# Graph layers on 3,125 nodes: counts built ahead of their groups, last chunks summed in freed banks, last steps reordered

### What does this kernel compute?

```python
e = (edge_feat @ We1 + be1) @ We2 + be2
msg = relu(e + x[src])
pooled = segment_sum(msg, dst)
h = (1 + eps) * x + pooled
h = bn(relu(bn(h @ Wm1 + bm1)) @ Wm2 + bm2)
x1 = layernorm(x + h)
out1 = x1 @ W1.T + b1
aggr = segment_sum(x1[src], dst)
out = layernorm(x1 + out1 + aggr @ W2.T + b2)
```

### Which lines change?

Counts: every fourth slot from 8 on builds the counts of two groups, twenty times, so that they come to run twenty groups ahead and end at slot 84; `mv` gets a second buffer. Pairs of the last two chunks (5 and 6) are then summed in banks 2 and 3, which the counts used, straight into the accumulators. A pair may be summed when its source block is done and its destination's counts are in, up to four slots before the destination's own rows are; `evict` comes later to match. The last group is added, passed through relu and summed tile by tile, and its last gather takes only the rows that exist. The steps of the last two blocks are written out in a new order, the bias matmuls go ahead of the data matmuls, and the outputs come in the order 5, 0, 1, 2, 3, 4, 6. The scratch for the gathers' descriptors is set to 8,192 bytes.

```diff
         self.d0, self.d1 = min(d for d, _ in pairs), max(d for d, _ in pairs) + 1
+        if slot is not None:
+            self.evict_slot = min(max(slot + 1, NODE_SLOT[self.d1 - 1] + READY), GROUPS)
         assert sorted({d for d, _ in pairs}) == list(range(self.d0, self.d1))
...
 FILL = 36
 LEAST = 12
+LATER = 4
...
+EXTRA_FROM, EXTRA_EACH, EXTRAS = 8, 4, 20
...
+def counted_in():
+
+    found, at = [], 0
+    for u in range(GROUPS):
+        n = 2 if u >= EXTRA_FROM and (u - EXTRA_FROM) % EXTRA_EACH == 0 and u < EXTRA_FROM + EXTRAS * EXTRA_EACH else 1
+        found.append(list(range(at, min(at + n, GROUPS))))
+        at = min(at + n, GROUPS)
+    return found
+
+
+COUNTED = counted_in()
+COUNT_SLOT = {v: u for u, vs in enumerate(COUNTED) for v in vs}
+HOLD_FROM = COUNT_SLOT[GROUPS - 1] + 1
+HELD = (5, 6)
...
     for u in range(GROUPS):
         room = FILL
-        while room >= PARTS:
+        held = sorted(((d, b) for d, b in left if d // ZONES in HELD and u >= HOLD_FROM
+                       and NODE_SLOT[b] + READY <= u), key=lambda p: p[::-1])[:room // PARTS]
+        fill[u] += [(None, pair) for pair in held]
+        left -= set(held)
+        room -= PARTS * len(held)
+        while room >= PARTS and u < GROUPS - 1:
             if not todo:
-                if len(sums) >= 2 and u < sums[-2].end_slot + 2:
-                    break
-                there = {c: sorted((d, b) for d, b in left if d in zones(c)
-                                   and max(NODE_SLOT[d], NODE_SLOT[b]) + READY <= u) for c in range(CHUNKS)}
+                there = {c: sorted((d, b) for d, b in left if d in zones(c) and c not in HELD
+                                   and NODE_SLOT[b] + READY <= u and NODE_SLOT[d] + READY <= u + 1 + LATER
+                                   and COUNT_SLOT[last_group(d)] < u) for c in range(CHUNKS)}
                 c = max(there, key=lambda c: len(there[c]))
-                if len(there[c]) < LEAST:
+                if len(there[c]) < LEAST or len(sums) >= 2 and u < sums[-2].evict_slot + 1:
                     break
                 now, todo = Sum(len(sums), c, there[c]), list(there[c])
                 sums.append(now)
...
     if todo:
-        now.end(now.pairs[:-len(todo)], GROUPS - 1)
+        now.end(now.pairs[:-len(todo)], GROUPS - 2)
...
-    EVICT.setdefault(min(s.end_slot + 1, GROUPS), []).append(s)
+    EVICT.setdefault(s.evict_slot, []).append(s)
...
         for c, b in itertools.product(range(CHUNKS - 1), range(BLOCKS)):
-            if (b, c) in taken or any((d, b) in LEFT for d in zones(c)):
+            if c in HELD or (b, c) in taken or any((d, b) in LEFT for d in zones(c)):
                 continue
...
-RING_END = (FAR - 2) // RING * RING
+RING_END = (COUNT_SLOT[FAR] - 2) // RING * RING
...
-        WORK = 6656
+        WORK = 6656 + GROUP * CCOLS // 2
...
-        mv = edge.take(GROUP * CCOLS // 2, F16).rearrange("p (j c) -> p j c", j=GROUP)
+        mv = edge.take(GROUP * CCOLS, F16).rearrange("p (g j c) -> p g j c", g=2, j=GROUP)
...
-        ACC_BANK = [4, 5, 6, 7, 2, 0, 1]
+        ACC_BANK = [4, 5, 6, 7, 0, 2, 3]
...
         def node_banks(q):
-            return (bank(6), bank(7)) if q < BLOCKS - 1 else (bank(2), bank(3))
+            return (bank(6), bank(7)) if q < BLOCKS - 1 else (bank(0), bank(1))
...
-        def node_y(pe, q):
+        def node_y(pe, q, parts=True):
             _, psY = node_banks(q)
-            pe.wait_ge(r_done, q + 1)
             if 0 < q < BLOCKS - 1:
                 pe.wait_ge(res_done, q)
+                if parts:
+                    pe.wait_ge(rest_done, q)
+            nc.tensor.matmul(psY[:, 0:D], brow[:, 3, :], brow[:, 0, :], start=True, stop=False)
+            pe.wait_ge(r_done, q + 1)
             for h in range(HALVES):
-                nc.tensor.matmul(psY[:, 0:D], rT[:, h, :], wm2[:, h, :], start=(h == 0), stop=False)
-            nc.tensor.matmul(psY[:, 0:D], brow[:, 2, :], brow[:, 0, :], start=False, stop=True).then_inc(y_done, 1)
+                mm = nc.tensor.matmul(psY[:, 0:D], rT[:, h, :], wm2[:, h, :], start=False, stop=(h == HALVES - 1))
+            mm.then_inc(y_done, 1)
...
         def node_out1(pe, q, parts=True):
             _, psY = node_banks(q)
-            pe.wait_ge(x1T_done, q + 1)
             if q:
                 pe.wait_ge(res_done, q)
                 if parts:
                     pe.wait_ge(rest_done, q)
-            nc.tensor.matmul(psY[:, D:3 * D], x1T[:, :], w12T, start=True, stop=False)
-            nc.tensor.matmul(psY[:, D:2 * D], brow[:, 2, :], brow[:, 1, :], start=False, stop=True).then_inc(o1_done, 1)
+            pe.wait_ge(y_sb, q + 1)
+            nc.tensor.matmul(psY[:, D:3 * D], brow[:, 3, :], brow[:, 1:3, :].rearrange("p k d -> p (k d)"), start=True, stop=False)
+            pe.wait_ge(x1T_done, q + 1)
+            nc.tensor.matmul(psY[:, D:3 * D], x1T[:, :], w12T, start=False, stop=True).then_inc(o1_done, 1)
...
         def gather(pool, u):
             for j in range(GROUP):
                 t = u * GROUP + j
-                pool.indirect_dma_start(gathered_tile(u, j), None, x, bass.IndirectOffsetOnAxis(idx[:, t:t + 1], 0))\
-                    .then_inc(gathered[u % RING], 16)
+                n = min(P, EDGES - t * P)
+                pool.indirect_dma_start(gathered_tile(u, j)[0:n, :], None, x,
+                                        bass.IndirectOffsetOnAxis(idx[0:n, t:t + 1], 0))\
+                    .then_inc(gathered[u % RING] if u < GROUPS - 1 else end_rows[j], 16)
...
+        def free(pe, c):
+
+            if c < 2:
+                pe.wait_ge(evicted[c], sum(s.bank == c for s in SUMS))
+            elif c == 2:
+                pe.wait_ge(x1T_done, BLOCKS - 1)
+            elif c == 3:
+                pe.wait_ge(res_done, BLOCKS - 1)
+                pe.wait_ge(rest_done, BLOCKS - 1)
+            elif c == 4:
+                pe.wait_ge(x1T_done, BLOCKS)
+            else:
+                pe.wait_ge(copied, TILES)
...
                 pe.wait_ge(od_done, v + 1)
                 if v:
                     pe.wait_ge(added, v)
-                pe.wait_ge(msg_done, v + 1)
+                if v < GROUPS - 1:
+                    pe.wait_ge(msg_done, v + 1)
                 for j in range(GROUP):
+                    if v == GROUPS - 1:
+                        pe.wait_ge(end_msg, j + 1)
                     mm = nc.tensor.matmul(psP, gathered_tile(v, j), od[:, v % 2, j, :],
                                           start=(j == 0), stop=(j == GROUP - 1))
                 mm.then_inc(p_done, 1)
...
             def fill(u):
                 for s, (d, b) in FILLERS[u]:
+                    if s is None:
+                        pe.wait_ge(lo_done, b + 1)
+                        add_pairs(pe, [(d, b)])
+                        continue
...
             for u in range(GROUPS):
-                counts(u, (0, 1))
+                for v in COUNTED[u][:1]:
+                    counts(v, (0, 1))
                 if u:
                     sums(u - 1)
-                counts(u, (2, 3))
+                for v in COUNTED[u][:1]:
+                    counts(v, (2, 3))
                 node_pe_counts(pe, u)
+                for v in COUNTED[u][1:]:
+                    counts(v, (0, 1))
+                    counts(v, (2, 3))
                 if u + 1 < GROUPS:
                     features(u + 1)
                 fill(u)
...
             for s in EVICT.get(u, []):
                 dve.wait_ge(sum_mm, s.index + 1)
+                dve.wait_ge(res_done, s.d1)
...
                 for j in range(GROUP):
                     t = v * GROUP + j
-                    if v:
-                        dve.wait_ge(mv_used, t - GROUP + 1)
-                    nc.vector.tensor_scalar(mv[:, j, :], iota[:, 0:CCOLS], m_key[:, t:t + 1],
+                    if v >= 2:
+                        dve.wait_ge(mv_used, t - 2 * GROUP + 1)
+                    nc.vector.tensor_scalar(mv[:, k, j, :], iota[:, 0:CCOLS], m_key[:, t:t + 1],
...
             for u in range(GROUPS):
...
                 if u == GROUPS - 1:
                     add(u - 1)
                 dve.wait_ge(e_done, u + 1)
-                dve.wait_ge(gathered[u % RING], 16 * GROUP * (u // RING + 1))
-                nc.vector.tensor_tensor(gathered_rows(u), psE.rearrange("p (b e) -> p b e", b=2),
-                                        gathered_rows(u), ALU.add).then_inc(sum_done, 1)
+                if u < GROUPS - 1:
+                    dve.wait_ge(gathered[u % RING], 16 * GROUP * (u // RING + 1))
+                    nc.vector.tensor_tensor(gathered_rows(u), psE.rearrange("p (b e) -> p b e", b=2),
+                                            gathered_rows(u), ALU.add).then_inc(sum_done, 1)
+                else:
+                    for j in range(GROUP):
+                        dve.wait_ge(end_rows[j], 16)
+                        nc.vector.tensor_tensor(gathered_tile(u, j), psE[:, j * D:(j + 1) * D], gathered_tile(u, j),
```

(191 more changed lines are left out.)

14 lines of the change are left out of this document (8 added, 6 removed).

### Where does the old version spend its time?

One profiled execution on the slowest core, in us unless ns is written; L12 is line 12 of the kernel. 1 busy time (PEld: TensorE's weight loads), 2 busy tenths in 40 slices (PEclk: granted clock), 3 DMA queues, 4 the chain that ended last, 5 costly groups with the idle time before them and its releaser, 6 DMA issues.

```text
span 584.5 us, 14427 instructions
## 1 busy us (share of the span) xinstructions
PE 492.3 (84%) x4288; PEld 395.4 (68%) x4288; DVE 407.1 (70%) x1712; ACT 327.8 (56%) x814; POOL 409.6 (70%) x423
## 2 busy tenths in 40 slices
PE   1299999998998888787877998898998988988991
PEld 0167677776776676566755876685777876867891
DVE  4697767768778867577776677767667777676353
ACT  1276666647656656455655565555555656564325
POOL 6777777777777777777777777777777777776000
PEclk9999999999567885598987888986987997899996
DMA  7623332333323332232333333232332333332003
GB/s 240 160 76 93 77 87 77 87 79 87 93 75 84 82 87 70 78 92 70 88 82 84 81 86 79 76 86 72 79 90 74 85 81 79 86 79 60 1 20 93
DMA packets 74337, 49.05 MB, mean 84 GB/s; under 512 B 53464, under 2 KB 67214, under 8 KB 74126
## 3 DMA queue, kind: packets, MB, share of 16 engines
q0 software_dynamic: 13312, 27.29, 16.6%
q1 hardware_dynamic: 60941, 20.77, 14.4%
HBM read 36.18 MB, written 1.60 MB: 65 GB/s over the span
## 4 chain that ended last, share of the span: by engine, by line
POOL 46%; PE 23%; issue 17%; DVE 8%; DMA 2%; ACT 1%; SPq 1%; DVEq 0%; ACTq 0%
POOL work L776 43%; PE ps L832 6%; PE ps L810 6%; PE ps L847 4%; POOL AT L776 3%; DVE work L909 2%; PE ps L567 1%; DMA work<-in_x,idx 1%; PE ps L822 1%; PE ps L636 1%; PE ps L587 1%; DMA bases<-in_first 1%; DVE work L941 1%; DVE work L899 1%; ACT work L1125 1%
## 5 line engine op out<-in xcount | busy, mean ns | idle before, releaser
L776 POOL DMA_INDIRECT work<-in_x,idx x336 | 329.7, 981 | 103.6 <-issue 101.5
L965 ACT CAST AT<-ps 128x350 f32 x416 | 197.0, 474 | 101.2 <-PE ps L850 63.6
L847 PE MATMUL ps<-work 128*128 128x350 f16 x416 | 141.2, 381 | 18.8 <-ACT AT L965 10.8
L909 DVE TENSOR_SCALAR work<-work 128x350 f16<-128x350 f16 x416 | 109.4, 319 | 22.4 <-PE ps L847 22.0
L832 PE MATMUL ps<-work 128*128 128x39 f32 x672 | 111.3, 323 | 7.2 <-issue 7.1
L832 PEld LDWEIGHTS ps<-work 128*128 128x128 f32 x672 | 104.0, 236 | 16.8 <-issue 11.2
L810 PE MATMUL ps<-AT 128*128 128x128 bf16 (+1 forms) x1575 | 111.5, 232 | 0.0
L941 DVE TENSOR_TENSOR work<-ps,work 128x512 f32<-128x512 f32 x84 | 57.9, 689 | 72.4 <-DMA work<-in_x,idx 72.1
L810 PEld LDWEIGHTS ps<-AT 128*128 128x128 f16 (+1 forms) x1575 | 103.2, 106 | 0.5
L847 PEld LDWEIGHTS ps<-work 128*128 128x128 f16 x416 | 55.9, 134 | 60.9 <-ACT AT L965 33.5
L776 POOL DMA_INDIRECT AT<-in_x,idx x80 | 78.9, 986 | 24.4 <-issue 23.8
(11 more groups left out here) (118 smaller groups left out, 463.8 us busy)
## 6 DMA issues: line engine op xcount, KB each, us to landing
work<-work SPq DMA_DIRECT2D x312, 32.0 KB
work<-in_x,idx POOLq DMA_INDIRECT x336
work<-in_efT SPq DMA_DIRECT2D x52, 64.0 KB
hT<-in_xT SPq DMA_DIRECT2D x1, 1600.0 KB, 11.3
xb<-in_x SPq DMA_DIRECT2D x25, 64.0 KB, 2.3
out<-work SPq DMA_DIRECT2D x6, 256.0 KB
AT<-in_x,idx POOLq DMA_INDIRECT x80
AT<-in_rows SPq DMA_DIRECT2D x1, 512.0 KB, 4.0
```

What stands on the lines that cost most here:

```text
L776: pool.indirect_dma_start(gathered_tile(u, j), None, x, bass.IndirectOffsetOnAxis(idx[:, t:t + 1], 0))\
L847: nc.tensor.matmul(psA[j % 2], own[j], mv[:, j, :], start=True, stop=False, skip_group_check=True).then_inc(mv_used, 1)
L909: nc.vector.tensor_scalar(mv[:, j, :], iota[:, 0:CCOLS], m_key[:, t:t + 1], None, ALU.is_equal).then_inc(mv_done, 1)
L965: nc.scalar.copy(AT[:, :, bass.ds(base[j], CWIN)], psA[j % 2].rearrange("p (a w) -> p a w", w=CWIN)).then_inc(copied, 1)
```

### What were the times without the change?

| | |
|---|---|
| time, median of 3 runs | 588.3 us (587.02 to 590.31) |
| time of the profiled execution | 586.26 us |
| its span | 584.5 us |
| mean granted clock of TensorE | 0.869 |
| TensorE matmuls busy | 492.3 us (84%) |
| VectorE busy | 407.1 us (70%) |
| ScalarE busy | 327.8 us (56%) |
| GpSimd busy | 409.6 us (70%) |
| moved by DMA | 49.05 MB |

### What did the forecast say?

The prediction took GpSimd's gathers to bound the loop, with a tail paced by the output fronts: 588.3 - 10.5 (shorter tail) + 2 (stalled gathers) is about 580 us, range 572 to 591.

### What happened to the run time?

Run time went up by 5.8%.

| | before | after |
|---|---|---|
| time, median | 588.0 us | 621.7 us |
| ratio of the two, 95% interval | | 1.058 (1.054 to 1.062) |
| time of the profiled execution | 586.26 us | 621.52 us |
| its span | 584.5 us | 619.7 us |
| end of the last gather | 538.4 us | 582.1 us |

The loop lost 43.7 us and the tail gained 8.5; the spans differ by 35.2.

What follows compares the result with a forecast made beforehand.

Steps and rivals of the forecast that it cites:

- the tail: After the loop: earlier parts and fewer matmuls start the output fronts sooner; span ends near 574, 10.5 us earlier.
- the loop over the groups: Loop over 104 groups: paced by GpSimd's gathers, about 5.1 us a group; the change keeps them, so no gain.
- the twenty extra groups of counts: Loop, one per four slots: TensorE falls behind by about 10 us until slot 28.
- the ring of gather buffers: Loop, eight buffers, later four: absorbs most of TensorE's lag; 2 us of stalled gathers charged.
- The price: Early loop: each extra count group takes about 2.4 us of TensorE and as much of the others.
- Its way to the slower side: Loop: full TensorE never catches up, shorter ring and halved scratch stall GpSimd, 15 us lost; about 593 us; slower 0.17.
- The first output front: Tail: held chunk 5 comes first, its front starting near 551.2, with the last block's parts ready near 550.3.
- the chain of the last block: Tail: by tiles and reordered, the last block's parts are ready some 4 us earlier, near 550.3.
- the 190 of the forecast: Tail: about 80 pairs left instead of 137, 16 into gaps, so about 190 matmuls or 11 us follow.
- the fronts: Tail: output fronts come every 1.9 us and, not TensorE, set the pace, with 22.8 us behind the first.

### Why was the prediction wrong?

The prediction said 580 us, in a range of 572 to 591; the kernel took 621.7. It had the loop over the groups bound by the gathers, which it was before: of the chain of waits from 180 to 480 us the gathers and the gaps between them made over nine tenths. It said that the twenty extra groups of counts would put TensorE some 10 us behind and that the ring of gather buffers would absorb all but 2 us. **This is the step that failed.** The last gather ended at 582.1 us instead of 538.4: 43.7 us lost, not 2.

**The main cause** is that the extra counts are tied to ScalarE's copies through the two PSUM banks that they share, at a place where TensorE's features, products and group sum stand behind them. TensorE may not start an extra count before ScalarE has emptied a bank, ScalarE's copies stand behind its relu, and the relu waits for VectorE's add. In one extra slot TensorE stood 2.9 us for that and went on at the pace of the copies; in all 14 extra slots with a wait of over 1 us it started 0.25 us behind the end of ScalarE's copy. Over the kernel its idle time before the 350-column count matmuls rose from 18.8 to 59.5 us. Slots 8 to 84 (a slot is one pass of the loop), in which the extra counts run, took 434 us instead of 382. Idle work that only imitates this, put into the kernel before, gave 437 us for these slots and a time of 638.2 us (ratio 1.091).

**The price was sought in the wrong quantity.** The prediction took the busy time of the extra matmuls, 2.4 us a slot, as what TensorE would fall behind. TensorE's share alone, added to the kernel before as idle work just ahead of the group's sum with nothing tied to it, left the time where it was (584.3 us, ratio 1.002). The share of all three engines without the ties made 596.6 us (1.022), with these slots at 395 us, 13 us longer. The other 39 of the 52 us are, by difference, the ties and the place; tying and moving the same idle work added 42 us. Part of that is slower matmuls: for the same work TensorE was busy 380.8 us in these slots when tied and 350.5 when loose, at a granted clock of 0.79 and 0.76.

**The ring does not absorb a lasting deficit.** It hid the lag until 188 us; from then on GpSimd stopped 25 times, 56.8 us in all. Between its stops GpSimd has only the gap of 0.3 us behind each gather, so nothing made them good. The longest, 11.8 us, came where the ring shrinks from eight buffers to four; by then the slots were already 16.9 us late. The shorter ring set when GpSimd stopped first, but it is not the reason for the loss: the tied idle work ran with eight buffers for eight groups more and stopped 19.5 us at their end, and with the shorter ring but no extra counts, GpSimd waited 1.8 us and its last gather ended at 538.6 us.

**Rivals of the prediction.** Its way to the slower side was 593 us, from 15 us lost in the loop: TensorE, already nearly full, does not catch up, and the shorter ring and the halved scratch for gather descriptors stall GpSimd. A loss in the loop came, 43.7 us and not 15, but not because TensorE was full: in the stretch from 100 to 120 us it was busy 15.5 us against 19.1 before. The scratch cost nothing that shows: a gather took 965 ns against 981, and its gap stayed 0.3 us.

**The tail was nearly right.** Predicted was a gain of 10.5 us, measured 8.5, counted from the last gather to the end. The first output front starts 0.9 us after the last block's parts instead of 7.5, as was said. The mis-sized term is the chain of the last block: forecast 4 us shorter, measured 1.7. A likely reason, which no run tests, is that the sum of the group before stood behind 36 products until 584.05 us, and VectorE adds the last group's tiles only behind that sum. Behind the parts stood 225 matmuls, not the 190 of the forecast, as the plan leaves 91 pairs and not 80; the first front did not wait for them. The prediction also read the fronts as coming every 1.9 us; only the first two do, the next ones came 2.2 to 2.6 us apart, which its sum did not use.

**What did not help** narrows the cause: in the change, a third one-hot buffer (622.6 us, 1.065), one-hots of 1 and 2 columns for the extra groups, which spare VectorE a part of their work (618.6 us, 1.058), the next group's features ahead of the extra counts (615.7 us, 1.056). Spreading the extra tiles, one a slot, made it worse (651.8 us, 1.116); VectorE waited 40.0 us for counts there from 180 to 480 us, which is likely but not shown to be why.

**What stays open** is how the 39 us divide between the waits on the banks, the place of the extra counts ahead of features, products and sum, and the slower matmuls; no run tied the extra counts elsewhere. The tie itself could not simply be dropped. The Trainium skill, page "PSUM — Partial Sum Buffer", section "PSUM bank collisions raise a hardware error", says that two engines must not use one bank in the same quadrant of 32 partitions at once; no run here shows such a collision.

### What carries over to other kernels?

Cost a piece of work that is moved by what its engine must wait for there, not by its busy time: look at which copy frees its bank and at what stands ahead of that copy on the other engine. A ring of buffers hides a late slot, but not a row of slots that are each longer than the transfer they follow. A bottleneck engine with no idle time cannot make good what it was stopped for. To tell load from ties, add the same work with idle operands, first loose and then tied.

### What did the runs show of the hardware?

TensorE's two clock levels can be read off the runs of products that fill the slots. In the kernel before, 36 matmuls of 128 columns took 3.84 us in one slot, at a granted clock of 0.50, and 2.04 us in another, at 1.00: 106.7 and 56.7 ns each (chain of waits, start and length):

```profile
321.04 3.84 PE ps L810 x36
...
541.11 2.04 PE ps L810 x36
```

The Trainium skill, page "TensorE: Matmul & The Clock Gate", section "Wait — 56ns, not 53.3ns?", gives 106.7 and 55.6 ns for back-to-back matmuls of 128 columns at 1.2 and 2.4 GHz. The trace agrees, with 106.7 and 56.7 ns.

The granted clock in these records does not always tell how fast the matmuls go. Two sums of a group in the kernel before, both in stretches with a granted clock of 1.00 (timeline):

```profile
105.11 1.91 PE L832 MATMUL ps<-work 128*128 128x39 f32 x8
```

```profile
539.49 1.06 PE L832 MATMUL ps<-work 128*128 128x39 f32 x8
```

The first is longer by 0.85 us for the same eight matmuls. In the 20 us around it, from 100 to 120 us, TensorE was busy 19.07 us; what held it down no run here shows.
